# A language-model block without loops: the layer norm on GpSimd, the gates only turning stored rows, attention's value products in one run

**Profile.** How to read it: one execution, slowest core, us unless ns; L and a number is a source line. 1 busy time by engine, 2 the same in 40 slices (tenths; PEclk the granted TensorE clock), 3 DMA queues, 4 the chain that set the end, 5 groups by cost and what they waited for, 6 DMA issues and landing times. The chain is left out here.

```text
span 2918.4 us, 68861 instructions
## 1 busy us (share of the span) xinstructions
PE 2609.0 (89%) x23640; PEld 1674.8 (57%) x23640; DVE 2044.1 (70%) x4817; ACT 1637.1 (56%) x2142; POOL 1024.3 (35%) x1108
## 2 busy tenths in 40 slices
PE   5888699999999965799993999999999999999997
PEld 3454256666666645566662666666566666666664
DVE  6887689889888856688874666666666666666653
ACT  5777499889888944433331444444444444444443
POOL 5776101111111124200001444545554544544543
PEclk9999689999999985699995999999999999999998
DMA  4666565555555429632223233333343333333222
GB/s 135 183 188 180 119 130 135 129 128 137 122 128 126 107 75 317 203 91 79 84 80 110 50 59 73 70 71 70 72 75 69 63 50 72 71 70 70 44 42 22
DMA packets 241099, 299.25 MB, mean 103 GB/s; under 512 B 45344, under 2 KB 209568, under 8 KB 240800
## 3 DMA queue, kind: packets, MB, share of 16 engines
q1 hardware_dynamic: 185504, 230.25, 29.0%
q0 software_dynamic: 55296, 65.05, 13.6%
HBM read 179.32 MB, written 103.28 MB: 97 GB/s over the span
## 5 line engine op out<-in xcount | busy, mean ns | idle before, releaser
L1598 POOL DMA_INDIRECT out<-experts_y,experts_ids x256 | 404.4, 1580 | 419.7 <-DVE experts_y L1697 361.2
L972 ACT CAST experts_h_hi<-experts_h_ps 128x512 f16<-128x512 f32 x384 | 224.7, 585 | 511.8 <-DVE experts_h_ps L982 503.6
L936 PE MATMUL experts_g_ps<-experts_chunks,experts_wgu 128*128 128x512 f16 x1920 | 478.7, 380 | 12.2 <-issue 10.6
L936 PE MATMUL experts_u_ps<-experts_chunks,experts_wgu 128*128 128x512 f16 x1920 | 478.3, 380 | 0.3
L982 DVE SCALAR_TENSOR_TENSOR experts_h_ps<-experts_u_ps,experts_silu 128x512 f32<-128x512 f32 x384 | 267.9, 698 | 277.7 <-PE experts_u_ps L936 260.1
L776 DVE TENSOR_SCALAR att_dist<-att_d_ps 128x384 f32<-128x384 f32 x768 | 389.3, 546 | 70.4 <-PE att_d_ps L665 70.3
L951 PE MATMUL experts_y_ps<-experts_wd,experts_h_hi 128*128 128x192 f16 x3072 | 411.9, 246 | 3.1 <-DVE experts_h_lo L990 1.2
L990 DVE TENSOR_TENSOR experts_h_lo<-experts_h_ps,experts_h_hi 128x512 f16<-128x512 f32 x384 | 264.6, 689 | 204.1 <-ACT experts_h_hi L972 204.1
L951 PE MATMUL experts_y_ps<-experts_wd,experts_h_lo 128*128 128x192 f16 x1536 | 377.9, 246 | 0.0
L1585 POOL DMA_INDIRECT experts_rows<-packs,experts_ids x256 | 248.8, 972 | 269.3 <-issue 140.8
L951 PEld LDWEIGHTS experts_y_ps<-experts_wd,experts_h_hi 128*128 128x128 f16 x3072 | 276.7, 98 | 107.6 <-DVE experts_h_lo L990 36.9
(11 more groups left out here) (218 smaller groups left out, 4813.6 us busy)
## 6 DMA issues: line engine op xcount, KB each, us to landing
att_moving<-stack SPq DMA_DIRECT2D x128, 192.0 KB
att_fixed<-stack SPq DMA_DIRECT2D x256, 96.0 KB
values<-emb_vals SPq DMA_DIRECT2D x64, 204.0 KB
att_vals<-values SPq DMA_DIRECT2D x64, 204.0 KB
h<-emb_h SPq DMA_DIRECT2D x64, 192.0 KB
att_hb<-h SPq DMA_DIRECT2D x64, 192.0 KB
h<-att_h SPq DMA_DIRECT2D x64, 192.0 KB
gates_h<-h SPq DMA_DIRECT2D x32, 384.0 KB, 4.1
```

The source lines that it names most:

```text
L936: last = pe.matmul(ps[:], w[:, s, f * P:(f + 1) * P], chunks[:, x, :], start=c == 0, stop=c == len(CHUNKS) - 1)
L972: self.nc.scalar.copy(self.h_hi[:, f % 3], self.h_ps[:]).then_inc(self.hi_done, 1)
L1598: nc.gpsimd.indirect_dma_start(out=out_dram, in_=y[:, a, s, :], in_offset=None, compute_op=ALU.add, out_offset=bass.IndirectOffsetOnAxis(a ...
```

**Timings so far.**

- median of three runs: 2917.53 us (2916.39 to 2920.03)
- profiled execution: its own time: 2920.38 us
- its span: 2918.4 us, 68861 instructions
- busy share of the span: PE 89%, DVE 70%, ACT 56%, POOL 35%
- instruction queues' traffic (q8 and q14): 3.00 and 0.95 MB

**Reference program.**

```python
h = tok(x, weight, weight_scale)              # x: 64 x 256 token ids; rows of 192
h = h + attn(layernorm(h), W_qkv, W_out, b_out)
h = h + ffn(layernorm(h), gate_weight, Wg, Wu, Wd, Ws_g, Ws_u, Ws_d)

# attn: 12 heads of 16, 64 sequences of 256
dist = l2_dist(Q); attn = softmax(-dist * scale); out = (attn @ V) @ W_out.T + b_out
# ffn: 16 experts, each takes its 2048 best tokens of 16384 (expert choice); hidden 768
scores = sigmoid(x @ gate_weight.T)
topk_score, topk_ids = top_k(scores.T, capacity)
y[topk_ids] += (silu(xg @ Wg.T) * (xg @ Wu.T)) @ Wd.T * topk_score
shared = silu(x @ Ws_g.T) * (x @ Ws_u.T) @ Ws_d.T
```

**Modification.** All loops are written out: `run_steps` calls each step with a plain number, dynamic addresses and the semaphore increments that went with them go. In attention the distances of four heads fill three banks of 512 columns (nine fills and clamps for twelve), the transposed corner has three buffers, and the three groups of value products follow each other at the end of a step. The bias is added to the residual rows on GpSimd instead of by two products per half sequence; the copy of the chunks moves from ScalarE to VectorE; moments stay in a ring of two, and GpSimd computes the layer norm and its split rows, which attention stores. The gate stage loads these rows, four blocks ahead, turns them, keeps them in place and takes the logits.

```diff
-def run_steps(eng, n, lead, lag, period, step):
-    ...
-        with eng.Fori(low // period, high // period) as turn:
-            for c in range(period):
-                step(At(turn, period, c))
-    ...
+def run_steps(n, lead, lag, step):
+    for i in range(-lead, n + lag):
+        step(At(i))
...
-        e10 = m.sb("e10", [P, 2, 4, P], F32)
+        e10 = m.sb("e10", [P, 3, 4, P], F32)
...
@@ attention, gpsimd
+            def add_bias(t):
+                ...
+                    nc.gpsimd.tensor_tensor(hb[:, a], hb[:, a], bias[:, None, :].to_broadcast([P, STEPS, D]),
+                                            ALU.add).then_inc(hb_done, 1)
...
+            def norm(t):
+                ...
+                pool.wait_ge(h1_done, t.times(1, 1))
+                pool.wait_ge(aggr_done, t.times(1, 1))
+                nc.gpsimd.tensor_scalar(var[:], mv[:, a, :, 1], EPS, None, ALU.add).then_inc(var_done, 1)
+                pool.wait_ge(var_done, t.times(1, 1))
+                nc.gpsimd.tensor_tensor(rstd[:], var[:], minus_half[:], ALU.pow).then_inc(rstd_done, 1)
+                ...
+                for s in range(STEPS):
+                    last = nc.gpsimd.tensor_scalar(work[:, s], h1[:, a, s], mv[:, a, s, 0:1], rstd[:, s:s + 1],
+                                                   ALU.subtract, ALU.mult)
+                ...
+                nc.gpsimd.tensor_copy(xpack[:, a, :, 0:D], work[:]).then_inc(xhi_done, 1)
+                pool.wait_ge(xhi_done, t.times(1, 1))
+                nc.gpsimd.tensor_tensor(xpack[:, a, :, D:2 * P], work[:, :, P:D], xpack[:, a, :, P:D], ALU.subtract)
+                nc.gpsimd.tensor_tensor(xpack[:, a, :, 2 * P:PACK], work[:, :, 0:P], xpack[:, a, :, 0:P],
+                                        ALU.subtract).then_inc(xlo_done, 1)
...
@@ attention, sync
+                    rows = pack_dram[SEQ * t.c:SEQ * t.c + SEQ, 0:PACK // 2].rearrange("(s p) d -> p s d", p=P)
+                    sp.dma_start(rows, xpack[:, a].bitcast(U32)).then_inc(pack_out[a], 16)
...
@@ attention, tensor
-            def distances(i, heads):
+            def fill(i, f):
...
+                a, g, kind = i.slot(2), f // 3, f % 3
...
+                need(pe, clamped, i.times(FILLS, f - 2))
+                if kind < 2:
+                    for j in range(2):
+                        h = 4 * g + 2 * kind + j
+                        last = pe.matmul(d_ps[kind][:, j * SEQ:(j + 1) * SEQ], fixed[:, a, h, 0:P], moving[:, a, h, :],
+                                         start=True, stop=True)
+                else:
+                    for j in range(4):
+                        h = 4 * g + j
+                        last = pe.matmul(d_ps[2][:, j * P:(j + 1) * P], fixed[:, a, h, P:SEQ], moving[:, a, h, P:SEQ],
+                                         start=True, stop=True)
+                last.then_inc(dist_mm, 1)
...
-                        for part in range(2):
-                            last = pe.matmul(x_ps[:, s * D:(s + 1) * D], share[:], bias_parts[:, part, :],
-                                             start=False, stop=part == 1)
...
             def step(i):
-                v, r = i.back(lag), i.back(turned_at)
-                distances(i, (0, 1))
-                turn_out(r, 0)
-                distances(i, (2, 3, 4))
-                turn_out(r, 1)
-                distances(i, (5, 6))
-                turn(v, 0)
-                distances(i, (7,))
-                project(i.back(post))
-                distances(i, (8,))
-                turn(v, 1)
-                values(v, 0)
-                distances(i, (9,))
-                turn_pack(r)
-                turn(v, 2)
-                values(v, 1)
-                distances(i, (10, 11))
-                values(v, 2)
+                v, r, p = i.back(lag), i.back(out), i.back(post)
+                fill(i, 0)
+                fill(i, 1)
+                turn(v, 0)
+                fill(i, 2)
+                turn_pack(p)
+                fill(i, 3)
+                turn(v, 1)
+                fill(i, 4)
+                turn(v, 2)
+                project(p)
+                fill(i, 5)
+                turn_out(r, 0)
+                fill(i, 6)
+                fill(i, 7)
+                for g in range(3):
+                    values(v, g)
+                turn_out(r, 1)
+                fill(i, 8)
...
@@ gates, tensor
+                if i.live(NK):
+                    a = i.slot(2)
+                    pe.wait_ge(pack_in[i.slot(LOADS)], i.use(LOADS, 16, 16))
+                    need(pe, first_kept, i.times(1, -1))
+                    need(pe, second_kept, i.times(1, -1))
                     for t in range(TILES):
                         for c in range(3):
                             cols = slice(t * P, (t + 1) * P)
                             last = pe.transpose(c_ps[a][:, c, cols] if c < 2 else d_ps[a][:, cols],
-                                                pack[:, a, t, c * P:(c + 1) * P], k["eye16"][:])
+                                                pack[:, i.slot(LOADS), t, c * P:(c + 1) * P], k["eye16"][:])
                     last.then_inc(turned, 1)
```

More of the change, by code:

```diff
@@ L45, with __init__ @@
 class At:
-    def __init__(self, turn, period, c):
-        self.turn, self.period, self.c = turn, period, c
+    def __init__(self, c):
+        self.c = c
     def back(self, lag):
-        return At(self.turn, self.period, self.c - lag)
+        return At(self.c - lag)
     def times(self, k, plus=0):
-        return self.turn * (self.period * k) + (self.c * k + plus)
+        return self.c * k + plus
     def slot(self, m):
@@ L62, in use, with need @@
     def use(self, m, k=1, plus=0):
-        return self.turn * (self.period // m * k) + (self.c // m * k + plus)
+        return self.c // m * k + plus
     def live(self, n):
-        return not isinstance(self.turn, int) or 0 <= self.c < n
-def run_steps(eng, n, lead, lag, period, step):
[L72 to L78, removed]
-        with eng.Fori(low // period, high // period) as turn:
-            for c in range(period):
-                step(At(turn, period, c))
[L82 to L90, removed]
+        return 0 <= self.c < n
+def run_steps(n, lead, lag, step):
+    for i in range(-lead, n + lag):
+        step(At(i))
+def need(eng, sem, value):
+    if value > 0:
         eng.wait_ge(sem, value)
-        if apart is not None and not isinstance(value, int):
-            eng.sem_inc(apart, 1)
 class Mem:
@@ L269, in step @@
                     nc.gpsimd.tensor_copy(picked[:, a, :], ids_of(t)).then_inc(picked_done, 1)
-                    need(pool, picked_done, t.times(1, 1), apart)
+                    need(pool, picked_done, t.times(1, 1))
                     for s in range(STEPS):
@@ L283, in ids_of @@
             def ids_of(t):
[L284 to L288, removed]
+                return k["ids"][:, STEPS * t.c:STEPS * t.c + STEPS]
+            run_steps(NB, 1, 1, step)
         @block.vector
@@ L329, in moments @@
                 if i.live(NB):
-                    need(dve, stat_done, i.times(1, 1), apart)
+                    need(dve, stat_done, i.times(1, 1))
                     for s in range(STEPS):
@@ L508, in seq_of @@
             def seq_of(t):
-                return t.c if isinstance(t.turn, int) else t.times(1)
-            run_steps(sp, NB, 0, 5, 2, step)
+                return t.c
+            run_steps(NB, 0, 5, step)
             for a in range(2):
@@ L550, in attention @@
         h1 = m.sb("h1", [P, 2, STEPS, D], F32)
-        stats = m.sb("stats", [P, STEPS, 6], F32)
         bias = m.sb("bias", [P, D], F32)
-        bias_parts = m.sb("bias_parts", [P, 2, D], F16)
-        share = m.sb("share", [P, P], F16)
+        stats, mv = m.sb("stats", [P, STEPS, 6], F32), m.sb("mv", [P, 2, STEPS, 2], F32)
+        var = m.sb("var", [P, STEPS], F32)
+        rstd, minus_half = m.sb("rstd", [P, STEPS], F32), m.sb("minus_half", [P, STEPS], F32)
+        work = m.sb("work", [P, STEPS, D], F32)
+        xpack = m.sb("xpack", [P, 2, STEPS, PACK], F16)
         d_ps = [m.bank(f"d_ps{i}") for i in range(3)]
@@ L560, in attention @@
         (dist_mm, clamped, rooted, exped, turned, e10_done, pv_done, o_done, ot_done, recip_done, att_done,
-         hi_done, lo_done, xt_done, chunks_done, wo_done, h1_done, stat_done, aggr_done, apart) = (m.sem(x) for x in (
+         hi_done, lo_done, xt_done, chunks_done, wo_done, h1_done, hb_done) = (m.sem(x) for x in (
              "dist_mm", "clamped", "rooted", "exped", "turned", "e10_done", "pv_done", "o_done", "ot_done",
[L563 to L567, removed]
+             "recip_done", "att_done", "hi_done", "lo_done", "xt_done", "chunks_done", "wo_done", "h1_done", "hb_done"))
+        (stat_done, aggr_done, var_done, rstd_done, xn_done, xhi_done, xlo_done) = (
+            m.sem(x) for x in ("stat", "aggr", "var", "rstd", "xn", "xhi", "xlo"))
```

(197 more changed lines are left out.)

151 lines of the change are left out of this document (61 added, 90 removed).

**Effect.** The edit cost 0.58% of the run time.

The changed kernel takes 2936.74 us (median of 8 runs, 2928.68 to 2948.29) against 2919.49 us before: ratio 1.0058, interval 1.0042 to 1.0075. It is slower by about 17 us, 0.6%, and the profiled executions differ by about as much (2937.0 against 2918.4 us of span).

A forecast was written before the change was run, and what follows sets the result against it. It took no one engine to bound the changing stages before, and VectorE to limit attention after. Gains of 25 + 11 + 30 + 20 + 45 = 131 us gave 2786 us, range 2735 to 2830.

The forecast's parts named there:

- attention would be set by VectorE's work: In attention, VectorE was to become the limit at about 10.1 us a sequence, down from about 10.3 us between turns.
- fewer short breaks on TensorE: In attention, TensorE was to lose four bias products and the short breaks between value products; no separate size given.
- The 20 us for attention: Gain in attention's steps between turns, booked as 0.3 us for each of 64 sequences.
- 25 us for six turns in attention: Gain from unrolling attention's loop over eight sequences: about 4 us lost at each of six turns.
- 11 us for those in the experts: Gain from unrolling the experts' loops: five or six turns, each costing TensorE 2.35 us.
- 30 us: Gain from unrolling the embedding's loop: 28 turns at about 1 us each, called the least certain term.
- 45 us less: Gain in the gates: 32 blocks at about 2.2 us each at clock 0.5, instead of 3.65 us.
- its shorter start: The gates' shorter start was to be eaten by the norm and the last store at attention's end.
- The other side I named: GpSimd's work and row stores slow attention to 13.5 us a sequence, time near 2990 us; slower given 0.04.

**Why the prediction was wrong, and where it was right.**

I forecast 2786 us and a gain of 131 us; the kernel lost 17 us. One step decided the sign: that attention would be set by VectorE's work, about 10.1 us a sequence, and gain 20 us. Attention lost 119 us instead, because the three groups of value products now follow each other in one run on TensorE.

- **VectorE's work was sized right, the step was not.** VectorE has 10.2 us of work in a step of the changed kernel, but the step takes 12.6 us at TensorE's full clock and 12.9 us on the mean in the middle of attention. I counted the value products in one run only as fewer short breaks on TensorE. In fact TensorE works 2.7 us there without giving VectorE anything, and VectorE, which had 1.6 us of work left when the run began, stands still for 1.7 us; later in the step TensorE stands still for 1.4 and 1.3 us behind VectorE, with the value products no longer there to fill the time.
- **The run in one is the main cause of the outcome.** With the three groups put apart again and all else of the change kept, the kernel took 2814.57 us, 122 us less, and attention 686 us where the changed kernel took 805 us; a step fell from 12.6 to 10.85 us with the same 10.2 us of work on VectorE. With the run kept and only the second turn of the outputs and the last fill moved ahead of it, the kernel took 2929.05 us: VectorE's wait of 1.7 us went and one of 1.5 us for the next distances came.
- **The 20 us for attention would not have come with the groups apart either.** A step then takes 10.85 us and not 10.1 us, and attention the 686 us that it took with its loops. The 20 us were loosely worked out, too: from 10.3 to 10.1 us is 0.2 us a sequence, and I booked 0.3 us; and between the loop's turns a step took 10.5 to 10.7 us before, not 10.3 us.
- **A part of the loss is TensorE's clock.** The granted clock was 0.97 in the middle of attention after the change and 1.00 with the groups apart. In 14 steps it was 0.88, ten products of the projection took 1.81 us instead of 0.99 us in one of them, and each took about 1.4 us longer than the other steps: together about 20 of the 119 us.
- **The loops: two terms near, one too large.** I took 25 us for six turns in attention and 11 us for those in the experts (five or six of 2.35 us are 12 to 14 us); with the loops alone written out these stages gave back 28 and 12.6 us. In attention there are five turns between six passes. The embedding gave 19 us where I had taken 30 us, 0.7 us for each of 28 passes where I had guessed 1 us. In the gates the turns cost nothing (120.2 us with and without).
- **The gates: right that they only load, turn and multiply, wrong on the clock.** I took 45 us less at half clock; they gave 72 us less, 48.3 us instead of 120.2 us. TensorE, busy 9.3 of 10 us in the middle of the stage where it had been busy 21 of 36.5 us, was granted 1.00 instead of 0.50 of its clock, and a block took 1.5 us (48.3 us for 32), not the 2.2 us that I took from half clock. The Trainium skill, page "TensorE: Matmul & The Clock Gate", section "What's actually happening", has two levels, 1.2 and 2.4 GHz, and activity that sets which one is granted; the trace agrees with the levels, 0.50 before and 1.00 after in the middle of this stage.
- **The start of the gates: right.** I took its shorter start to be eaten by the norm and the last store at attention's end. From the last turn of the outputs to the first turn in the gates it took 18.6 us before and 19.1 us after.
- **The other side I named was the wrong one.** I saw the danger in GpSimd's work and the row stores slowing VectorE and the loads (near 2990 us, a sum that still held attention's 20 us gain and would be some 20 us more without it). Without the layer norm's arithmetic on GpSimd the kernel took 2936.45 us, as good as the same; with all of GpSimd's work and the stores, but the groups of value products apart, attention took 686 us; and VectorE's statistics over 192 columns took 352 ns before and after, with GpSimd busy 80 and 301 of 560 us. The Trainium skill, page "SBUF — State Buffer", section "Who interferes with whom", says that a VectorE instruction with at most one input in SBUF, outside the two-port modes, does not contend with GpSimd; the trace agrees for these statistics, whose one input lies there.

The sum, by the stages' marks: embedding -18, attention +119, gates -72, experts -13, the rest +3, together +19 us, the difference of the two profiled spans. Of attention's +119 us, the loops gave -28, the run in one about +119, and another +28 remain when the value products are apart (686.0 against 658.0 us with the loops alone written out). Of these 28 us some 18 lie in the middle, where a step takes 10.85 us against 10.53 us, and about 10 in the last seven steps (72.4 against 62.6 us). In the middle VectorE does 0.36 us more a sequence (10.19 against 9.83 us) and the step is 0.32 us longer, which fits VectorE as the limit; that the copy of the chunks, 0.55 us, is the main part of it was only argued. The nine larger fills and clamps, the third buffer and the bias on GpSimd were not tried one by one.

**What to carry to other kernels.**

The busiest engine's work is a lower bound of a step, not its time: where two engines feed each other through a few buffers, ask for how long each works on things that give the other nothing, and how much queued work the other holds at that moment. Work that nobody waits for (here the value products) is best put where its engine would otherwise wait, not gathered in one piece. And a change of many parts that ends level may hide a gain: here 122 us could be had back by the order of three calls. An engine's work in a step, summed over one step of the trace, tells this at once: 10.2 us on VectorE in a step of 12.6 us means that something other than its work sets the step.

**What the runs showed of the hardware that was not expected.**

- The turn of a loop has no fixed price. In attention five steps at a turn took 14.8 to 15.3 us where their neighbours took 10.5 to 10.7 us, and writing the loop out gained 28 us in all; the embedding gained 19 us for 28 passes (0.7 us each), the gates nothing. What sets it was not tried.
- TensorE's clock can lengthen a step that it does not fill. In attention after the change it was busy 8.93 of 12.58 us at a granted clock of 1.00 and 10.34 of 13.99 us at 0.88: the step grew by as much as TensorE's work, with VectorE's work the same 10.22 us.
- In the gates TensorE ran at half clock all through before, busy 21 of 36.5 us in their middle, and after the change at full clock, busy 9.3 of 10 us; one transpose fell from 314 to 219 ns in its record.
- GpSimd took 1011 ns to scale 128x192 values and 719 ns to raise two values per partition to a power; VectorE took 376 ns for the first shape in the embedding's norm. It cost nothing here, since GpSimd waited 5.5 us a sequence for VectorE anyway.
